# Transposing three own tiles by DMA instead of on TensorE, and moving one eviction and three loads

### What is the reference?

```python
xn  = layernorm(x)                        # x: (2, 4096, 2048)
Q   = relu(xn @ Wq.T + bq) * decay;  K = relu(xn @ Wk.T + bk) * decay
V   = xn @ Wv.T + bv                      # 16 heads of 128
KV  = einsum("bhnd,bhne->bhde", K, V);  Z = 1 / (Q . Ksum + 1e-6)
att = (Q @ KV * Z) @ Wo.T + bo
h   = silu(xn @ lut[gate_idx].T) * (xn @ lut[up_idx].T)
out = x + att + h @ lut[down_idx].T       # indices into a table of 16 values
```

### What does the change do?

Own tiles 5, 6 and 7 are no longer transposed by TensorE: SyncE sends a DMA transpose of the normalized tile straight into xown, with a semaphore for each tile, and their K products wait for that. VectorE evicts the fourth K (unit 3) ahead of tile 4's statistics. SyncE sends the load of tile 4 after the fourth K weight chunk (was the third), of tile 5 after the second V chunk (was the first), of tile 6 after the fourth V chunk (had no such wait). TensorE's order and the evictions of the first 8 units are rearranged to match.

```diff
--- before.py
+++ after.py
@@ -31,6 +31,7 @@
 WCH = 16
 NW3 = 6
 NVF = 6
+PT = 5
 LN_EPS = 1e-5
 Z_EPS = 1e-6
 
@@ -295,6 +296,7 @@
         s_xa = sem("s_xa")
         s_xb = sem("s_xb")
         s_xe = sem("s_xe")
+        s_xd = [sem(f"s_xd{i}") for i in range(OT - PT)]
         s_k = sem("s_k")
         s_v = sem("s_v")
         s_kv = sem("s_kv")
@@ -513,7 +515,9 @@
             vector.wait_ge(s_sq, t + 1)
             vector.reciprocal(rstd[:, 0:1], sdev[:])
             vector.drain()
-            if t > OT:
+            if t == OT:
+                vector.wait_ge(s_xd[1], 16)
+            else:
                 vector.wait_ge(s_xe, 16 * (t - OT))
             for g in range(2):
                 vector.tensor_scalar(xn[:, g * 1024 : (g + 1) * 1024],
@@ -526,6 +530,12 @@
             if p >= OT + 2:
                 sync.wait_ge(s_v, first_unit(p - 1))
             sync.dma_start_transpose(xmid[p % 2][:], xns[xn_slot(p)][:]).then_inc(s_xe, 16)
+
+        def own_dma(sync, t):
+            sync.wait_ge(s_n0, t + 1)
+            sync.wait_ge(s_n1, t + 1)
+            sync.dma_start_transpose(xown[:, :, t * 128 : (t + 1) * 128],
+                                     xns[xn_slot(t)][:]).then_inc(s_xd[t - PT], 16)
 
         def k_bank(u):
             return kfirst_bank[u] if u < 8 else kvbank[2 * (u - 8) % 3]
@@ -547,8 +557,11 @@
                     tensor.wait_ge(s_ke, 5)
                 elif u > 5:
                     tensor.wait_ge(s_ve, (2, 4)[u - 6])
-                tensor.wait_ge(s_xa, u + 1)
-            elif c == 2:
+                if u < PT:
+                    tensor.wait_ge(s_xa, u + 1)
+                else:
+                    tensor.wait_ge(s_xd[u - PT], 16)
+            elif c == 2 and u < PT:
                 tensor.wait_ge(s_xb, u + 1)
             if u == 0:
                 tensor.wait_ge(s_wk0[c], 16)
@@ -708,15 +721,22 @@
                         sync.dma_start(out=dk_sb[:], in_=dkc).then_inc(s_dk, 16)
                 for t in range(4, OT):
                     if t == 4:
-                        sync.wait_ge(s_wk0[2], 16)
+                        sync.wait_ge(s_wk0[3], 16)
                     elif t == 5:
-                        sync.wait_ge(s_wv0[0], 16)
+                        sync.wait_ge(s_wv0[1], 16)
+                    elif t == 6:
+                        sync.wait_ge(s_wv0[3], 16)
                     sync.wait_ge(s_n0, t - 3)
                     sync.wait_ge(s_n1, t - 3)
                     sync.dma_start(out=xts[t % 4][:],
                                    in_=xb[t * 128 : (t + 1) * 128, :]).then_inc(s_x[t % 4], 16)
-                    if t in (5, 7):
-                        dec_idx(sync, (t - 5) // 2)
+                    if t == 5:
+                        dec_idx(sync, 0)
+                    elif t == 6:
+                        own_dma(sync, 5)
+                dec_idx(sync, 1)
+                own_dma(sync, 6)
+                own_dma(sync, 7)
                 kd = 0
                 for u in range(4, NU):
                     p, r = OT + (u - 28) // 4, (u - 28) % 4
@@ -814,7 +834,9 @@
                     if j == 1:
                         gpsimd.dma_start(out=bk_bf[:, 512:2048], in_=bk[:, 512:2048]).then_inc(s_bk, 16)
                     elif j == 2:
-                        gpsimd.wait_ge(s_t, 2 * OT)
+                        gpsimd.wait_ge(s_t, 2 * PT)
+                        for i in range(OT - PT):
+                            gpsimd.wait_ge(s_xd[i], 16)
                     for c in range(4):
                         gpsimd.dma_start(out=wv_bf[:, j, 4 * c : 4 * c + 4, :],
                                          in_=wv[j, :, c * 2048 : (c + 1) * 2048]).then_inc(s_wv[j], 16)
@@ -870,21 +892,20 @@
                 scalar.wait_ge(s_sc8, 1)
                 for p in range(8):
                     scalar.reg_load(rsc[p], sc8[0:1, p : p + 1].bitcast(I32))
-                for t in (4, 5):
-                    ln_root(scalar, t)
-                    ln_norm_act(scalar, t)
-                    own_evict_a(scalar, t)
+                ln_root(scalar, 4)
+                ln_norm_act(scalar, 4)
+                own_evict_a(scalar, 4)
+                ln_root(scalar, 5)
+                ln_norm_act(scalar, 5)
                 dec_act(scalar, PL_A[4])
                 ln_root(scalar, 6)
                 ln_norm_act(scalar, 6)
                 for u in range(5):
                     v_evict(scalar, u)
-                own_evict_a(scalar, 6)
                 ln_root(scalar, 7)
                 ln_norm_act(scalar, 7)
                 v_evict(scalar, 5)
                 dec_act(scalar, PL_A[5])
-                own_evict_a(scalar, 7)
                 v_evict(scalar, 6)
                 dec_act(scalar, PL_A[7])
                 v_evict(scalar, 7)
@@ -949,30 +970,26 @@
                 vector.drain().then_inc(s_sc8, 1)
                 vector.wait_ge(s_bk0, 16)
                 vector.wait_ge(s_dk, 16)
-                for u in range(3):
+                for u in range(4):
                     k_evict(vector, u)
                 ln_stats(vector, 4)
-                k_evict(vector, 3)
                 ln_scale(vector, 4)
                 ln_norm_lead(vector, 4)
                 own_evict_b(vector, 4)
                 ln_stats(vector, 5)
                 ln_scale(vector, 5)
                 ln_norm_lead(vector, 5)
+                dec_code(vector, 0)
                 k_evict(vector, 4)
-                own_evict_b(vector, 5)
-                dec_code(vector, 0)
                 ln_stats(vector, 6)
                 ln_scale(vector, 6)
                 ln_norm_lead(vector, 6)
-                k_evict(vector, 5)
-                own_evict_b(vector, 6)
                 ln_stats(vector, 7)
                 ln_scale(vector, 7)
                 ln_norm_lead(vector, 7)
+                k_evict(vector, 5)
                 dec_dve(vector, PL_A[4])
                 k_evict(vector, 6)
-                own_evict_b(vector, 7)
                 dec_dve(vector, PL_A[5])
                 k_evict(vector, 7)
                 dec_dve(vector, PL_A[7])
@@ -1050,31 +1067,29 @@
                     k_first(tensor, 3, c)
                 for u in range(4):
                     k_first(tensor, u, 3)
-                for c in range(2):
-                    for u in range(4):
-                        v_first(tensor, u, c)
+                for u in range(4):
+                    v_first(tensor, u, 0)
+                v_first(tensor, 0, 1)
+                v_first(tensor, 1, 1)
                 own_pe(tensor, 4)
-                v_first(tensor, 0, 2)
-                v_first(tensor, 1, 2)
+                v_first(tensor, 2, 1)
+                v_first(tensor, 3, 1)
                 for c in range(4):
                     k_first(tensor, 4, c)
-                v_first(tensor, 2, 2)
-                v_first(tensor, 3, 2)
+                for u in range(4):
+                    v_first(tensor, u, 2)
                 for c in range(3):
                     v_first(tensor, 4, c)
-                own_pe(tensor, 5)
                 for u in range(5):
                     v_first(tensor, u, 3)
                 for c in range(4):
                     k_first(tensor, 5, c)
-                own_pe(tensor, 6)
                 for c in range(4):
                     v_first(tensor, 5, c)
                 for u in range(3):
                     kv_mm(tensor, u)
                 for c in range(4):
                     k_first(tensor, 6, c)
-                own_pe(tensor, 7)
                 kv_mm(tensor, 3)
                 kv_mm(tensor, 4)
                 for c in range(4):
```

### Where does the old version spend its time?

How to read it: one execution, slowest core, us unless ns; L and a number is a source line. 1 busy time by engine, 2 the same in 40 slices (tenths; PEclk the granted TensorE clock), 3 DMA queues, 4 the chain that set the end, 5 groups by cost and what they waited for, 6 DMA issues and landing times.

```text
span 2074.0 us, 30880 instructions; the slowest of 8 cores (2067.5 to 2074.0 us)
## 1 busy us (share of the span) xinstructions
PE 2048.5 (99%) x10049; PEld 952.3 (46%) x10049; DVE 1746.6 (84%) x2247; ACT 1851.6 (89%) x1156; POOL 146.7 (7%) x255
## 2 busy tenths in 40 slices
PE   5999999999999999999999999999999999999999
PEld 2544444444444444444444444444444444444444
DVE  5677788888889888888987888888887998979896
ACT  2799999999999999999998989999898998979895
POOL 1200000000000000001000000000000011101010
PEclk9999999999999999999999999999999999999999
DMA  9991224343344333349234445445455577969672
GB/s 217 197 206 71 83 103 127 127 122 107 110 120 140 124 103 129 105 137 199 91 132 135 160 150 153 155 145 165 148 163 162 163 224 211 243 175 247 186 216 92
DMA packets 150528, 313.50 MB, mean 151 GB/s; under 512 B 76386, under 2 KB 76514, under 8 KB 146146
## 3 DMA queue, kind: packets, MB, share of 16 engines
q1 hardware_dynamic: 110914, 176.77, 27.4%
q0 software_dynamic: 34704, 117.46, 23.0%
q10 hardware_dynamic: 4752, 17.30, 2.5%
HBM read 253.82 MB, written 74.97 MB: 159 GB/s over the span
## 4 chain that ended last, share of the span: by engine, by line
PE 98%; DMA 2%; DVE 0%; issue 0%; POOL 0%; DVEq 0%; SPq 0%; POOLq 0%
PE kvb L1125 24%; PE pp L585 13%; PE pp L596 13%; PE kvb L1153 9%; PE ps_o L585 7%; PE ps_o L596 7%; PE pp L1125 5%; PE pp L1153 4%; PE pp L1106 3%; PE kvb L1139 3%; PE ps_o L1106 2%; PE ps_o L1153 2%; PE kvb L636 1%; PE pp L1139 1%; DMA wk_bf<-wk 1%; PE kvb L570 1%
## 5 line engine op out<-in xcount | busy, mean ns | idle before, releaser
L388 ACT ACTIVATE pln<-gi,bi 128x2048 uint16<-128x2048 bf16 x870 | 1683.9, 1993 | 114.2 <-DVE wdec L432 112.2
L432 DVE TENSOR_TENSOR wdec<-wdec,pln 128x2048 uint16<-128x2048 uint16 x903 | 1096.5, 1221 | 74.6 <-ACT pln L388 36.8
L1125 PE MATMUL kvb<-xown,wring 128*128 128x512 bf16 x2304 | 506.7, 379 | 0.0
L1125 PEld LDWEIGHTS kvb<-xown,wring 128*128 128x128 bf16 x2304 | 223.7, 98 | 262.5
L596 PE MATMUL pp<-wv_bf,xmid 128*128 128x512 bf16 x1024 | 231.5, 379 | 0.0
L585 PE MATMUL pp<-wk_bf,xmid 128*128 128x512 bf16 x1024 | 231.3, 379 | 0.0
L1153 PE MATMUL kvb<-w3r,hT 128*128 128x512 bf16 x820 | 201.0, 379 | 0.0
L596 PEld LDWEIGHTS pp<-wv_bf,xmid 128*128 128x128 bf16 x1024 | 100.3, 98 | 120.7
L585 PEld LDWEIGHTS pp<-wk_bf,xmid 128*128 128x128 bf16 x1024 | 97.0, 98 | 105.7
L357 POOL DMA_DIRECT2D gi<-gidx x76 | 43.1, 567 | 1255.0 <-ACT pln L388 982.3
L1153 PEld LDWEIGHTS kvb<-w3r,hT 128*128 128x128 bf16 x820 | 80.2, 98 | 96.7
(11 more groups left out here) (133 smaller groups left out, 1673.0 us busy)
## 6 DMA issues: line engine op xcount, KB each, us to landing
wring<-wh SPq DMA_DIRECT2D x86, 512.0 KB, 3.9
gi<-gidx POOLq DMA_DIRECT2D x76, 512.0 KB, 3.9
wh<-wdec POOLq DMA_DIRECT2D x67, 512.0 KB, 4.8
xt<-xb SPq DMA_DIRECT2D x32, 1024.0 KB, 6.5
wh<-wdec SPq DMA_DIRECT2D x60, 512.0 KB, 3.6
w3r<-wh SPq DMA_DIRECT2D x41, 512.0 KB, 8.3
gi<-gidx ACTq DMA_DIRECT2D x33, 512.0 KB, 5.7
gi<-gidx SPq DMA_DIRECT2D x20, 512.0 KB, 6.6
```

Of the source, the lines that this page charges most:

```text
L388: scalar.activation(out[:], gi[k % 2][:].bitcast(BF16), AF.Abs, bias=bi8[:, p : p + 1], scale=rsc[p]).then_inc(s_pl, 1)
L432: vector.tensor_tensor(wdec[k % 2][:], wdec[k % 2][:], pln[(7 * k + m) % NS][:], ALU.min).then_inc(s_mn, 1)
L1125: i = tensor.matmul(bank[g % 6][:], wring[k % 3][:, dc * 128 : (dc + 1) * 128], xown[:, dc, h2 * 512 : (h2 + 1) * 512], start=(dc == 0), s ...
```

### What were the times without the change?

| what | value |
|---|---|
| device time, median of 3 runs | 2175.85 us (2076.03 to 2211.21) |
| profiled execution: its own time / span of its slowest core | 2075.55 us / 2074.0 us |
| TensorE matmul (PE) busy | 2048.5 us, 99% |
| ScalarE (ACT) / VectorE (DVE) busy | 1851.6 us, 89% / 1746.6 us, 84% |
| chain of work that ended last | PE 98%, DMA 2% |
| mean DMA rate over the span | 151 GB/s |

### Faster or slower?

The edit cost 1.3% of the run time.

With the change the kernel took 2099.73 to 2105.61 us in its three comparable runs, against 2076.03 and 2076.55 us before: a ratio of 1.0127, 95% interval [1.0093, 1.016], so 1.3% slower, about 26 us. (The medians over all runs, 2104.04 and 2126.2 us, mix in runs in which the cores of one die ran at a lower clock and took longer; the ratio leaves those out.) The profiled execution took 2099.73 us, the span of its slowest core 2098.1 us (core 7), 24.1 us more than core 4 before.

A forecast was written before the change was run, and what follows sets the result against it. It took TensorE as the bound, busy 2048.5 of 2074.0 us. About 10 us gained, less 3 to 5 and 4 to 8 us of waits, was summed to a 1 us loss on 2075.55 us: 2077 us, range 2062 to 2190 us.

The forecast's parts named there:

- TensorE's early pauses: TensorE's idle time, almost wholly in the first of 40 slices, 52 us, where the change acts; TensorE bounds the kernel.
- The pause at the fourth K eviction: TensorE idles 4.67 us while VectorE handles tile 4's load and statistics before evicting the fourth K; the change removes this.
- its slow restart: After that idle time eight matmuls take 3.38 us, against 1.89 us for the next eight; about 2.5 us more lost.
- six half-tile transposes: Transposes taken off TensorE, 0.61 us each at most: 3.7 us at most, by the overlap rather 2.7 us saved.
- 3 to 5 us of the pause return ahead of tile 4's transpose: Tile 4 is sent later, its transpose behind four fewer V quarters, so TensorE again waits 3 to 5 us there.
- 4 to 8 us of waiting for the transposes, over three tiles: TensorE waits 4 to 8 us in all for DMA transposes before K products, despite about 17 us of other work.
- The strongest way to the other side: Each DMA transpose queues for a whole congested load, second weight quarter late: three 15 us waits, about 2120 us; over 2% slower: 0.04.
- the working: The estimate from work alone, without the spread of the kernel before: 2064 to 2095 us.

### Why was the prediction wrong?

The main cause of the measured outcome: the three transposes were moved onto DMA engines that were full of weight loads, and a DMA transpose progresses there by packets, not by bytes. Between 66 and 74 us with the change, the weights' queue and the transposing queue each passed 385 packets; one transpose of 128 x 2048 is 2080 packets. Tile 5's transpose so took 30.4 us to land, and TensorE, which takes its work in order, stood still for 22.75 us. With the weights held back until the transposes were done, the same transpose landed in at most 7.5 us and TensorE did not wait for it; the kernel still took 2095.11 us, because TensorE then waited 4.88 and 13.61 us for the weights. With only the reordering, and TensorE's own transposes put back, the kernel took 2076.04 us, beside 2076.06 us before. The first of these runs shows what slows the transposes, the second that they are the whole loss.

Point by point:

- *TensorE's early pauses bound the kernel here.* Right: unit 8, the first of the second weight quarter, began 24.3 us later with the change, and the whole kernel was 24.1 us longer.
- *The pause at the fourth K eviction, its slow restart and six half-tile transposes are worth about 10 us; 3 to 5 us of the pause return ahead of tile 4's transpose.* About right in the profiled core of the change. The return was 3.29 us. Up to tile 5's product, its own wait left out, the change was 3.6 us ahead, and the terms that act up to there (4.67, 2.5 and about 0.9 us for one tile's transposes, less 3 to 5 us) give 3 to 5 us; the two later tiles' transposes gave back something under 2 us. The reordering by itself, by these terms worth 2 to 4 us, gained nothing (ratio 1.0, [0.9989, 1.0011]): waits of one to four us at other places took the pause's place. Two slips beside it: the change takes two V steps away from ahead of tile 4's transpose (8 before, 6 after), not four, and the terms at their middles add up to about 0, not to a loss of 1 us.
- *4 to 8 us of waiting for the transposes, over three tiles.* This is the step that failed. It took the landing time from two kinds of rows, transposes on quieter queues (5.5 to 9.6 us) and plain loads in the busy stretch (15.3 us), and let the transpose behave like a load. But a load of x is 1 MB in packets of about 8 KB (from 54 to 56 us of the run with tile 7's load sent earlier 81 of them carried 0.66 MB, so about 130 for the load, an estimate), and the transpose is 2080 packets of about 0.26 KB; beside a queue of 3.2 KB packets it landed in 30.4 us, twice the load. The waits were 22.75 and 3.32 us, 26.1 us in place of 4 to 8 us.
- *Not in the sum at all:* that the blocked issue holds up what stands behind it on SyncE. The issue took 23.95 us (3.82 us without the weights beside it), so tile 7's load went out at 81.76 us and its transpose was late too; with this load sent ahead of tile 5's transpose, TensorE's wait for tile 7 was gone. Nor was the clock after these waits in the sum: TensorE's granted clock stood at 0.50, the 1.2 GHz level, while it idled from 70 to 88 us, and the next 16 matmuls took 5.27 us, against 3.62 us at the 2.4 GHz level. With 5.30 us after the second wait that is 3.3 us in all.
- *The strongest way to the other side: each transpose queues for a whole congested load, and the second quarter of the weights is late as well, three waits of 15 us.* The right place, but not the mechanism: one transpose waited for longer than a load, one not at all and one 3.32 us, and the second quarter was not late (TensorE did not pause at unit 8). It was priced at about 2120 us, in the part given 4 chances in 100.
- *2077 us, range 2062 to 2190 us, within 2%.* The forecast was a loss of about 1 us, no change to speak of; the measured loss was about 26 us. The times of 2099.73 to 2105.61 us lie outside the 2064 to 2095 us of the working, and inside the stated range only because its upper end was taken from the spread of the kernel before. That the change stayed within 2% was right by the size of the loss (1.3%), not by the reasoning.

The Trainium skill, page "DMA: Bandwidth & Descriptors", section "Queues, rings and completion order", says that each DMA engine goes round the queues that have work and switches at packets. The trace agrees, with 385 packets of either queue in 8 us and 550 of either in 12 us of another run. By this sentence a transpose beside a bulk load would have been priced by its number of packets, and the trace of the kernel before has that number: around one DMA transpose of a tile of the same size, from 252 to 257 us, it counts 2080 packets under 512 B.

Left open: whether a smaller pause of the weights (for the issue of each transpose alone) would make the change pay was not tried.

### What carries over to other kernels?

Price a transfer that shares the DMA engines by its packets and by the size of the packets on the other queue; a time measured in a quiet stretch holds only there. Before work is moved off an engine onto DMA, look at the DMA row of the slices: where it reads 9, the transfer needs either a gap in the bulk loads or enough work ahead of its consumer, and the gap has its price: with the weights held back the kernel still took 2095.11 us. And look at what stands behind it on its queue and what its completion releases: with tile 7's load sent earlier, the next weights went out earlier too, and the kernel became slower (2111.06 us in one run, against 2099.73 to 2105.61 us with the change).

### What did the runs show of the hardware that was not expected?

- Two queues on the same engines share by packets, one for one: 385 to 385 and 365 to 364 with the change, 550 to 550 with tile 7's load sent earlier, with 95 to 97% of the time going to the queue with the large packets. In the first 5 us after the transpose's issue it was otherwise (6 of its packets to 206 of the weights'); why is not shown.
- A transfer sent later on another queue slows one already under way: four chunks sent 14 us after the transpose lengthened its landing from 30.4 to 46.4 us (one run, with tile 7's load sent earlier).
- The issue of a DMA transpose holds its engine's instruction stream while the DMA engines are busy: 23.95 and 26.12 us beside the full load, 13.17 us beside half of it, 3.82 us beside none.
